# Maxima of two heads in one bank and one reduce, with a new order of the attention's events

### Which function is being tuned?

```python
kqv = layernorm(x) @ W_kqv                       # x: 2 x 2048 x 256, 16 heads of 16
score = einsum('bqhd,bkhd->bhqk', q, k) / sqrt(256) + m * (key - query)
score = where(causal, score, -inf)
attn = softmax(score)                            # over the keys
x = x + layernorm(einsum('bhqk,bkhd->bqhd', attn, v))
h = silu(x_ln @ w1.T * w1_s) * (x_ln @ w2.T * w2_s)   # x_ln = layernorm(x), 256 -> 1024
h = gelu(h @ h1.T * h1_s)                        # 1024 -> 1024
h = gelu(h @ h2.T * h2_s)                        # 1024 -> 1024
x = x + layernorm(h @ w3.T * w3_s)               # 1024 -> 256
```

### Which lines change?

- Units of two heads of a lane (h and h + 2) whose diagonal block is 128 or 256 keys wide become one unit (the `+` in UNITS): the products go side by side into one bank, and one reduce gives both maxima. A group then has 144 units for 160.
- ORDER and UNITS are new strings; LEAD is 68 units for 80, spread otherwise over the projections' blocks.
- The flag that tells whether the weights are exact is taken in the last group instead of the one before it, and its reduction over the partitions comes after the rounding of the weights.
- In the last layer, the tiles 0 and 1 of a block sum 7 of their 8 chunks each before either takes the last.
- VectorE splits the second block's tokens (both halves) before it turns to the statistics of the third block.
- `prepare` moves from step 22 to 29 of the last group, and the ring's banks are numbered the other way round.

```diff
@@ -126,8 +126,8 @@
 
 
 STEPS = [(i, j) for i in range(QB) for j in range(NT * (i + 1))]
-LEAD = 80
-PREPARE_STEP = 22
+LEAD = 68
+PREPARE_STEP = 29
 RING = 3
 P_SLOTS = 3
 KEYS_STEP, QUERIES_STEP = 1, 5
@@ -135,7 +135,7 @@
 FIN_PIECES = LAYER1_PIECES + HC
 WEIGHT_STEPS = 2 * LAYER1_PIECES + HC
 CUTS = 2 * GH
-FLAG_STEP = 20
+FLAG_STEP = 21
 
 
 def first_step(i):
@@ -149,28 +149,29 @@
 
 
 ORDER = (
-    "mm103m2mv m0m1mm23mmv 1mmm0v m23mm10mt230mm1v "
...
+    "mm10mv m23m1m0t23mmv mm01m3v 2m10mm2mm310mm32cv "
...
 ).replace(" ", "")
 
 
-UNITS = [[(int(u[0], 16), int(u[1]), int(u[2])) for u in text.split()] for text in (
-    "010 130 120 300 330 000 210 020 100 030 320 200 310 110 220 230",
-    "531 621 601 711 700 631 400 431 500 620 520 630 600 710 530 730 701 410 720 401 610 721 430 421 "
...
+UNITS = [[(int(u[0], 16), int(u[1]), int(u[2]), len(u) - 2) for u in text.split()] for text in (
+    "000+ 010+ 330 200 230 110+ 100+ 320 210 300 220 310",
...
 )]
 
 
@@ -237,7 +238,7 @@
         out.append(("load", n + 1, 0))
     if s == QUERIES_STEP and n + 1 < GROUPS:
         out.append(("load", n + 1, 1))
-    if n == GROUPS - 2 and s == FLAG_STEP:
+    if n == GROUPS - 1 and s == FLAG_STEP:
         out.append(("flag", 0, None))
     if n == GROUPS - 1 and s == PREPARE_STEP:
         out.append(("prepare", 0, None))
@@ -264,7 +265,7 @@
 
 SCHEDULE = numbered(attention_schedule())
 LAST_RINGED = SCHEDULE[-1][3]
-EARLY = {3: (0, 16), 4: (16, 32), 5: (32, 48), 6: (48, 64), 7: (64, LEAD)}
+EARLY = {3: (0, 12), 4: (12, 26), 5: (26, 40), 6: (40, 54), 7: (54, LEAD)}
 SEGMENTS = 2 * DC + 2
 
 
@@ -293,8 +294,8 @@
 
 def unit_on_pe(nc, pe, env, n, unit, at):
 
-    t, h, c = unit
-    p, e = h // 2, h % 2
+    t, h, c, heads = unit
+    e = h % 2
     w = max_width(t, c)
     bank = env["ring"][at % RING]
     rows = slice(HALF * e, HALF * e + R_CUT)
@@ -302,10 +303,13 @@
     diagonal = c == t // NT
     if at >= RING:
         pe.wait_ge(env["ring_used"], at - RING + 1)
-    last = nc.tensor.matmul(bank[:, 0:w], env["qs"][n % 2][p][rows, t * P:(t + 1) * P],
-                            env["ks"][n % 2][p][rows, c * TB:c * TB + w], start=True, stop=not diagonal)
-    if diagonal:
-        last = nc.tensor.matmul(bank[:, w - P:w], env["rank"][whole, 0, :], env["rank"][whole, 1, :], start=False, stop=True)
+    for k in range(heads):
+        p = h // 2 + k
+        last = nc.tensor.matmul(bank[:, k * w:(k + 1) * w], env["qs"][n % 2][p][rows, t * P:(t + 1) * P],
+                                env["ks"][n % 2][p][rows, c * TB:c * TB + w], start=True, stop=not diagonal)
+        if diagonal:
+            last = nc.tensor.matmul(bank[:, (k + 1) * w - P:(k + 1) * w], env["rank"][whole, 0, :], env["rank"][whole, 1, :],
+                                    start=False, stop=True)
     last.then_inc(env["max_ps"][e], 1)
 
 
@@ -319,10 +323,12 @@
 
 def unit_on_dve(nc, dve, env, unit, at, order, ends):
 
-    t, h, c = unit
+    t, h, c, heads = unit
     part_max = env["part_max"]
+    w = max_width(t, c)
+    scores = env["ring"][at % RING][:, 0:heads * w].rearrange("p (k w) -> p k w", k=heads)
     dve.wait_ge(env["max_ps"][h % 2], order)
-    nc.vector.reduce_max(part_max[:, h, t, c:c + 1], env["ring"][at % RING][:, 0:max_width(t, c)], axis=AX.X).then_inc(env["ring_used"], 1)
+    nc.vector.reduce_max(part_max[:, h:h + 2 * heads - 1:2, t, c], scores, axis=AX.X).then_inc(env["ring_used"], 1)
     for i in ends:
         dve.wait_ge(env["ring_used"], at + 1)
         nc.vector.tensor_reduce(env["neg_max"][i % 2][:, 0:GH, :], part_max[:, :, NT * i:NT * (i + 1), 0:i + 1],
@@ -566,16 +572,19 @@
                     split_first(g - 1)
                 early(g, 0)
                 early(g, 1)
+                if g == 0:
+                    for c in range(DC):
+                        x_lo(1, c)
                 if g + 2 < BLOCKS:
                     find_stats(g + 2)
                 early(g, 2)
                 early(g, 3)
                 if g + 2 < BLOCKS:
                     normalise(g + 2)
-                if g + 1 < BLOCKS:
+                if 0 < g < BLOCKS - 1:
                     x_lo(g + 1, 0)
                 early(g, 4)
-                if g + 1 < BLOCKS:
+                if 0 < g < BLOCKS - 1:
                     x_lo(g + 1, 1)
                 early(g, 5)
 
@@ -843,13 +852,13 @@
                 pool.wait_ge(checked, CHECK_STEPS * last + 1)
                 split(n)
             pool.wait_ge(split_done, 4 * (GROUPS - 1))
-            pool.wait_ge(flag_done, 1)
-            nc.gpsimd.partition_all_reduce(env["inexact"][:, :], flag[:, :], P, RMAX).then_inc(inexact_done, 1)
-            pool.wait_ge(inexact_done, 1)
             pool.wait_ge(loaded[(GROUPS - 1) % 2], placed(GROUPS - 1))
             round_weights(nc, pool, env, range(LAYER1_PIECES, FIN_PIECES), raw_in, w_split)
             pool.wait_ge(pv_done, len(STEPS) * (GROUPS - 1))
             round_weights(nc, pool, env, range(LAYER1_PIECES), raw_in, w_split)
+            pool.wait_ge(flag_done, 1)
+            nc.gpsimd.partition_all_reduce(env["inexact"][:, :], flag[:, :], P, RMAX).then_inc(inexact_done, 1)
+            pool.wait_ge(inexact_done, 1)
             with pool.Fori(0, 2) as k:
                 pool.wait_ge(env["stats"], STATS * k + STATS)
                 inverse_deviation(nc, pool, env["mv"], env["tmp"], env["rs"], env, env["rstd"], 2 * k)
@@ -1587,16 +1596,22 @@
                 else:
                     pe.wait_ge(w3_lo_done, len(HALVES))
                 pairs = passes(w3h, w3l, bh, bl, exact)
-                for t in range(NT):
-                    pe.wait_ge(y_done, NT * g + t + 1)
-                    n = 0
-                    for c in range(HC):
+                def part(t, first, end):
+                    for c in range(first, end):
                         if t == 0:
                             pe.wait_ge(bl_done, HC * g + c + 3)
-                        for w, a in pairs:
+                        for n, (w, a) in enumerate(pairs):
                             last = nc.tensor.matmul(ps_y[t][:, 0:D], a[:, c, t * P:(t + 1) * P], w[:, c, :],
-                                                    start=(n == 0), stop=(n == len(pairs) * HC - 1))
-                            n += 1
+                                                    start=c == 0 and n == 0, stop=c == HC - 1 and n == len(pairs) - 1)
+                    return last
+
+                for t in range(2):
+                    pe.wait_ge(y_done, NT * g + t + 1)
+                    part(t, 0, HC - 1)
+                for t in range(NT):
+                    if t >= 2:
+                        pe.wait_ge(y_done, NT * g + t + 1)
+                    last = part(t, HC - 1 if t < 2 else 0, HC)
                     last.then_inc(y_ps, 1)
 
             def blocks(exact):
@@ -1677,7 +1692,7 @@
                 env["neg_max"] = [ctx.enter_context(nc.sbuf_tensor(f"neg_max{n}", [P, P // NT, NT], F32)) for n in range(2)]
                 for name in ("cut_hi", "cut_lo"):
                     env[name] = [ctx.enter_context(nc.sbuf_tensor(f"{name}{n}", [GH * NT, P], F32R)) for n in range(2)]
-                env["ring"] = [ctx.enter_context(nc.psum_tensor(f"ring{n}", [P, TB], F32)) for n in range(RING)]
+                env["ring"] = [ctx.enter_context(nc.psum_tensor(f"ring{n}", [P, TB], F32)) for n in range(RING)][::-1]
                 for name in ("ring_used", "max_done", "cut_ps", "cut_part", "cut_set", "first_slopes"):
                     env[name] = outer.enter_context(nc.semaphore(name))
                 env["max_ps"] = [outer.enter_context(nc.semaphore(f"max_ps{e}")) for e in range(2)]
```

More of the change, by code:

```diff
@@ L151 @@
 ORDER = (
-    "mm103m2mv m0m1mm23mmv 1mmm0v m23mm10mt230mm1v "
[L153 to L161, removed]
-).replace(" ", "")
-UNITS = [[(int(u[0], 16), int(u[1]), int(u[2])) for u in text.split()] for text in (
[8 rows of a table removed]
+    "mm10mv m23m1m0t23mmv mm01m3v 2m10mm2mm310mm32cv "
+    "m013mmv 2mm1v 0mmmv mm321mm02m3mm01mm2m3mv "
+    "mm01mv mm320mv mm12mv mm310mm3120mt23mmv "
+    "v 1mm0m23m0m1m3m2v mm102mv m3m01t32mmv "
+    "m1032mmv 1mm0m23v 0m1mm32v 1m0mcm23mv "
+    "0m2mm1v m3mm01v mm2301mv mm2301cv "
+    "m2m3m1v m0m2m3v m10mm23t01mm23mv m1m30mv "
+    "m201mmv 3mm21mv m03mm2v m01m3m2mv "
+    "10m32mmv m1m023mv c0m213mmv m01mm32v "
+    "m01mm23v mm10m23m1m0v m230mmv m2m1v "
+    "3"
+).replace(" ", "")
+UNITS = [[(int(u[0], 16), int(u[1]), int(u[2]), len(u) - 2) for u in text.split()] for text in (
[8 rows of a table added]
 )]
```

### Where does the old version spend its time?

How to read it: one execution, slowest core, us unless ns; L and a number is a source line. 1 busy time by engine, 2 the same in 40 slices (tenths; PEclk the granted TensorE clock), 3 DMA queues, 4 the chain that set the end, 5 groups by cost and what they waited for, 6 DMA issues and landing times. The chain is left out here.

```text
span 1560.4 us, 26314 instructions
## 1 busy us (share of the span) xinstructions
PE 1522.7 (98%) x9888; PEld 1015.4 (65%) x9888; DVE 1087.1 (70%) x2177; ACT 879.1 (56%) x1155; POOL 382.2 (24%) x267
## 2 busy tenths in 40 slices
PE   6999999999999999999999899999999999999998
PEld 5775555455554555545554378888888888888886
DVE  6879999999999999999998165443334354444443
ACT  4436777767767777677777734444333653333332
POOL 2131754919549190300312010000000000000000
PEclk9999999999999999999999999999999999999999
DMA  6428225061250702307311132112220562222221
GB/s 179 119 77 130 70 43 104 29 111 62 45 101 29 113 33 49 57 2 103 110 42 35 36 122 95 54 54 81 81 81 40 195 250 81 81 81 81 81 81 41
DMA packets 42098, 126.94 MB, mean 81 GB/s; under 512 B 8241, under 2 KB 22449, under 8 KB 35649
## 3 DMA queue, kind: packets, MB, share of 16 engines
q1 hardware_dynamic: 33792, 95.49, 24.2%
q0 software_dynamic: 8208, 30.15, 6.1%
HBM read 69.24 MB, written 30.75 MB: 64 GB/s over the span
## 5 line engine op out<-in xcount | busy, mean ns | idle before, releaser
L325 DVE TENSOR_REDUCE part_max<-ring 128x1 f32<-128x512 f32 (+3 forms) x1280 | 696.4, 604 | 48.4 <-PE ring L305 24.9
L871 ACT ACTIVATE att_probs<-att_ps_s 128x1024 f32<-128x1024 f32 (+3 forms) x640 | 547.8, 898 | 212.4 <-PE att_ps_s L935 110.3
L305 PE MATMUL ring<-att_ks,att_qs 56*128 56x512 f32 (+3 forms) x640 | 214.3, 426 | 1.6 <-DVE part_max L325 1.0
L305 PE MATMUL ring<-wide 56*128 56x512 f32 (+3 forms) x640 | 207.8, 427 | 2.1 <-DMA wide<-kq_early 0.8
L1084 PE MATMUL fin_ps<-fin_hh,h1h 128*128 128x512 f32 x512 | 200.3, 391 | 0.0
L1084 PE MATMUL fin_ps<-fin_hl,h1h 128*128 128x512 f32 x512 | 199.4, 389 | 0.0
L1084 PE MATMUL fout_ps<-ah,wide 128*128 128x512 f32 x512 | 199.2, 389 | 0.0
L1084 PE MATMUL fout_ps<-al,wide 128*128 128x512 f32 x512 | 198.4, 387 | 0.0
L932 PE MATMUL att_ps_s<-wide 58*128 58x512 f32 (+3 forms) x640 | 186.9, 413 | 1.3 <-ACT att_probs L871 0.2
L932 PE MATMUL att_ps_s<-att_qs,att_ks 58*128 58x512 f32 (+3 forms) x640 | 180.4, 416 | 5.6 <-ACT att_probs L871 4.8
L305 PEld LDWEIGHTS ring<-att_ks,att_qs 56*128 56x128 f32 x640 | 103.1, 185 | 94.7 <-DVE part_max L325 85.0
(11 more groups left out here) (156 smaller groups left out, 2382.6 us busy)
## 6 DMA issues: line engine op xcount, KB each, us to landing
h<-fin_ho SPq DMA_DIRECT2D x16, 1024.0 KB, 3.9
att<-h SPq DMA_DIRECT2D x8, 2048.0 KB, 8.8
raw<-in_h POOLq DMA_DIRECT2D x24, 512.0 KB, 4.1
raw<-in_h2w SPq DMA_DIRECT2D x12, 512.0 KB, 4.2
raw<-in_w POOLq DMA_DIRECT2D x10, 512.0 KB, 4.1
xs<-in_x SPq DMA_DIRECT2D x9, 512.0 KB, 4.4
vs<-qkv_vt POOLq DMA_DIRECT2D x8, 544.0 KB, 4.1
att_ks<-xo_xn SPq DMA_DIRECT2D x32, 128.0 KB
```

The costliest lines, as they stand in the source:

```text
L305: last = nc.tensor.matmul(bank[:, 0:w], env["qs"][n % 2][p][rows, t * P:(t + 1) * P], env["ks"][n % 2][p][rows, c * TB:c * TB + w], start= ...
L325: nc.vector.reduce_max(part_max[:, h, t, c:c + 1], env["ring"][at % RING][:, 0:max_width(t, c)], axis=AX.X).then_inc(env["ring_used"], 1)
L871: nc.scalar.activation(probs[k % P_SLOTS][:, 2 * p:2 * p + 2, skip:TB], ps_s[p][:, :, skip:TB], ACT.Exp).then_inc(exp_done, 1)
```

### How long did it take before?

| what | before |
|---|---|
| time, median of 3 | 1560.69 us (1557.75 to 1562.83) |
| profiled execution, its own time | 1562.24 us, span 1560.4 us |
| busy over the span: PE, DVE, ACT, POOL | 1522.7, 1087.1, 879.1, 382.2 us |
| busy from 300 to 400 us (attention): PE, DVE, ACT | 99.51, 94.49, 72.89 us |
| busy from 800 to 840 us: PE, DVE, ACT | 39.69, 38.48, 28.61 us |
| busy from 840 to 880 us: PE, DVE, ACT | 36.04, 16.26, 32.98 us |
| reduces of maxima (line 325), all | 1280, 696.4 us busy, 48.4 us idle before them |
| GpSimd's wait for the flag (line 847) | 102.1 us, once |
| PE's longest wait for the split of the projections' tokens (line 520) | 2.3 us |

### Faster or slower?

New time over old: 0.9973, so close to no change.

| | before | changed |
|---|---|---|
| time, median of 20 runs | 1561.36 us (1557.75 to 1567.15) | 1556.40 us (1554.38 to 1564.61) |
| ratio to before | | 0.9973, 95% interval 0.9961 to 0.9984 |
| span of the profiled execution | 1560.4 us | 1553.5 us |
| first product of the feed-forward part starts at | 892.05 us | 892.14 us |
| first product of its second half starts at | 1253.40 us | 1251.94 us |

The kernel is 0.27% faster, 4.2 us by the ratio; 18 us were forecast. The two profiled executions reach the feed-forward part at the same time, so the projections and the attention together show no gain. 5.4 us of the 6.9 us between the spans lie behind the first product of the second half, that is in the last layer's stage.

The account below looks back on a forecast made before the run. VectorE was taken to bound the attention. Merged reduces 14 us, last layer 3 us and second block's tokens 1.5 us made about 18 us together, giving 1542 us, range 1532 to 1555 us.

Parts of the forecast that it names:

- the attention's merged reduces: Attention: one reduce for each pair, 116 of 128 pairs counting, saves 18 us on VectorE, of which 14 us show.
- VectorE sets the pace of the attention: Attention: VectorE, busy 94.49 us from 300 to 400 us, nearly all reduces of maxima, sets the pace.
- three to four fifths: Attention: share of the 18 us saved on VectorE expected to show; the rest goes to TensorE-VectorE handovers and ScalarE.
- TensorE's room: Attention: TensorE has room, as its weight loads for the maxima stood 132.6 of 600 us waiting for a reduce.
- The merge's price: Attention: each merged pair saves 156 or 153 ns on VectorE; 16 pairs a group, 2.5 us; 19.8 us in all.
- a worse order as the way to a slower kernel: Attention: new order meets ScalarE or banks worse, costing 26 us against 22 gained, near 1566 us; slower had chance 0.04.
- The last layer: Last layer: a 0.4 us stall per block is covered by the second tile's seven chunks, 3 us in eight blocks.
- The second block's tokens: Early in the projections: splitting these tokens earlier ends a wait of 2.3 us; counted as 1.5 us.
- The flag: Flag for exact weights: GpSimd's wait for it was off the path and stays there; no gain counted.

### Why was the prediction wrong?

**The main cause of the outcome.** The kernel became 4.2 us faster because in the last layer two tiles sum seven of their eight chunks before either takes the last, which covers TensorE's wait for it. With that part alone the kernel before took 1556.72 us, a ratio of 0.9973, the same as with the whole change; a block of the second half took 36.69 us for 37.44. The attention brought nothing: a group of four heads took 96.6 us before and 96.7 after. 1542 us were forecast, with 14 of the 18 us of gain from the attention's merged reduces.

**The step that failed: that VectorE sets the pace of the attention, so that three to four fifths of what is taken from it come back as time.** With the reduces over full blocks cut to half their elements, 25.5 us of VectorE's 87 us per group went, and a group fell by 1.0 us, to 95.7. With 9.0 us taken from TensorE's products of the values it fell by 4.1 us, and with some 8 us taken from its products for the maxima by 2.9. These three trials were made in the new order. So more of a group's 96.7 us hangs on TensorE's in-order stream, with what it waits for at its handovers, than on VectorE. No engine's shortening came back in full, so no single one sets it. ScalarE's part is open, since no kernel shortened its exponentials; the gaps of TensorE's load queue that ended within 150 ns of one make 18.0 us in five groups, those that ended so with a reduce 36.9.

**How the rows misled.** Two readings went wrong.

- VectorE's 94.49 us busy of 100 was read as a full engine. Its reduces overlap: one of 512 elements that is fed without a break starts 598 ns after the one before it, though each lasts 681 ns. By these steps (598, 465, 332 and 208 ns for 512, 384, 256 and 128 elements) a group of before needs 83.1 us of reduces and some 88 us with VectorE's other work, so about 8 of 96.6 us were free, not 5.
- The 132.6 us of the 600 us from 200 to 800 us in which weight loads for the maxima stood "waiting for a reduce" were read as TensorE's room. A gap ends with the last semaphore, but its length is that of the load queue's silence, and this queue is silent too while the array works. The kernel before shows it in its timeline (start us, us, engine, line, and in brackets the idle time and what ended it):

```profile
401.37 1.28 DVE L325 TENSOR_REDUCE part_max<-ring 128x1 f32<-128x512 f32 x2
...
401.39 1.06 PE L956 MATMUL att_ps_o<-att_probs,vg 128*32 128x512 f32 x7
...
402.38 0.18 PEld L305 LDWEIGHTS ring<-att_ks,att_qs 56*128 56x128 f32 x1 [0.84 <-DVE part_max L325]
```

VectorE's two reduces here start at 401.37 and 401.97 us. One ended at 402.05, the load came 0.33 us later, at 402.38, and in its 0.84 us of "idle" TensorE did the values' products. Over five groups of before, of 120.6 us of such gaps only 49.8 us ended within 150 ns of the reduce named; in the changed kernel it was 36.9 of 119.5. The values' eight products take 996 ns at 512 queries, and 34.7 us in a group (28 sets of 996 ns and 4 each of 782, 569 and 356), in which no product for a maximum or a score starts.

**The merge's price: mis-sized by a factor of two.** The prediction took the durations, 287 and 418 ns, and got 155 ns for each reduce saved. By the steps from start to start a merge saves 2 x 208 - 332 = 84 ns at 128 elements and 2 x 332 - 598 = 66 ns at 256, 1.2 us per group for 2.5. The Trainium skill prices VectorE's built-in operations in this way in "Vector Engine (DVE) Microarchitecture Reference", section "5.2 Measured stream behaviour on trn2", on streams of integers: 1.0417 ns per column, and about 75 ns per instruction "after queue overlap". The trace agrees on the slope (133 ns for 128 elements more) and shows a little less for the fixed part: 598 - 533 = 65 ns.

**What the prediction left out: that the order itself has a price.** It named a worse order as the way to a slower kernel, and put it aside. In the old order, with each pair merged where its first unit had stood, a group took 99.6 us and the kernel 1573.8 us, 16 to 17 us more than without the merge (the last layer's new order in both). The new order brings a group back to 96.7 us. Within it the merged reduce still helps: read by two reduces, a merged unit makes a group 97.1 us and the kernel about 5.5 us slower, some 3 us of that, by an estimate, with a lower granted clock. Of the 1.0 to 1.2 us per group that the second reduces cost, 0.4 us came back as time, two fifths and not three to four. In the old order VectorE stood idle 3.1 us per group ahead of merged reduces, until the unit's last product was done, for 0.3 us in the new one and 1.6 us ahead of the same reduces before the merge. Whether that comes from two products of one lane in a row, from a bank held longer or from the banks' new numbering was not separated.

**The last layer: right in mechanism, too small in size.** 0.4 us per block was forecast for TensorE's wait for the last chunk, 3 us in all, since a product was put at 6.25/50 = 0.125 us; the 50 products counted start right behind the wait, and the first of them still takes 0.22 us. Fed ones take 0.120, so the stall was 0.75 us. The whole stage gained 5.4 us, after 0.6 us lost at the kernel's end.

**The second block's tokens**, split earlier on VectorE, were given 1.5 us. TensorE's longest wait for the split fell from 2.3 to 0.9 us, but the trace shows no gain: the first exponential starts at 122.1 us for 120.8 before, and over the first 100 us the products for maxima wait 3.2 us for the DMA that brings their operand, for 0.8 before. This part was not run alone, and one stretch of 3.4 us at half the clock lies ahead of both.

**The flag** was said to be off the path. That may hold for GpSimd's wait of 102.1 us, but not for the flag's own reduce on VectorE, which was given no price: it lasts 1.21 us, TensorE then stood idle for 1.00 us, and in the kernel before with the last layer's part alone its group took 97.9 us for 96.6, at full clock. The change moved it into the last group: the sixth full group fell to 96.7 us, and the last one took 91.3 us for 89.1. What of these 2.2 us is the flag's was not tried, as the order and the preparation of the weights changed there too. Together the move brought nothing that can be seen: the feed-forward part starts at 892.1 us in both.

### What carries over to other kernels?

Price an instruction on a pipelined engine by the step from start to start of fed ones, not by its duration, and read a wait as a wait only where its releaser ended just before it. Where three engines hand over through a few banks in a fixed order, busy shares do not say which one sets the pace: taking work from one engine in a trial kernel that leaves it out shows how much of it comes back. Take a little and not only a lot: here VectorE gave back two fifths of about 1 us, and a twenty-fifth of 25.5 us. A change that merges units of a tuned order has to be priced in that order first: in the order made for it one reduce for two was worth 0.4 us per group, in the old one the merge cost 3.

### What did the runs show of the hardware?

- A set of eight products for values (128 x 32 stationary, four column groups, f32) takes 996, 782, 569 and 356 ns at 512, 384, 256 and 128 columns, to the nanosecond the same nearly every time; 1.67 ns per column and 142 ns more.
- A reduce with two outputs costs as much as one of the same elements with one: 598 ns from start to start at 512 elements and 332 at 256; in the kernel with the old order and merged units it was 608 and 341.
- The stretches at half the clock lasted 3.41, 6.83 or 10.24 us in these profiles, other than the last one of each. The mean granted clock was 0.996 in the profile of before and 0.978 in the kernel with narrower products for the maxima, where such stretches came, among others, at 429, 524, 716 and 811 us, 95.6 us apart or twice that. Its groups that had one took 96.3 to 99.2 us for 93.8. The kernel with narrower values had 0.989, and the one with two reduces for a merged unit, whose products are those of the changed kernel, 0.992 in the median of ten runs for 0.995; what brings the lower clock on was not found.
